# The matmuls beside of a 3x3 convolution on tiles of 128 by 64 instead of 64 by 64

### What does this kernel compute?

```python
x = x + conv3x3(sign(gn(x)), sign(L0_conv_weight))      # 64 -> 64 channels, padding 1
x = x + L1(gn(x))                                       # w_out . (gelu(h1) * h2)

def L1(x):
    h = einsum('oc,bchw->bohw', w_in, x)                # 64 -> 256 channels
    hf = rfft2(patches of 8x8 of h) * fft_params
    h = irfft2(hf)
    h = depthwise_conv3x3(h, w_dw)
    x1, x2 = split(h, 2, axis=1)
    return einsum('oc,bchw->bohw', w_out, gelu(x1) * x2)  # 128 -> 64 channels
```

### What was edited?

The weights for the rows beside become 128 rows deep, with zeros in the half that doesn't belong to the tap. Both matmuls of a column shift then read all 128 partitions of `signs`, and each writes its 64 of the 128 output partitions as before. The weights' tile grows from 576 to 768 columns.

```diff
+CONV_COLUMNS = 3 * (2 * C + 2 * C)
...
-        w_conv = sb("w_conv", [128, TAPS * C], BF16)
+        w_conv = sb("w_conv", [128, CONV_COLUMNS], BF16)
...
-        w0_sb = start_room[:, 0:TAPS * C]
+        w0_sb = start_room[:, 0:CONV_COLUMNS]
...
                 for dx in range(3):
-                    of = w_conv[:, 384 + C * dx:384 + C * dx + C]
-                    nc.tensor.matmul(bank[64:128], of[0:64], signs[0:64, row + 1:row + 1 + PAIRS, dx:dx + W],
+
+                    of = [w_conv[:, 384 + 128 * dx + C * p:384 + 128 * dx + C * p + C] for p in range(2)]
+                    nc.tensor.matmul(bank[64:128], of[0], signs[:, row + 1:row + 1 + PAIRS, dx:dx + W],
                                      start=False, stop=(dx == 2))
-                    last = nc.tensor.matmul(bank[0:64], of[64:128], signs[64:128, row - 1:row - 1 + PAIRS, dx:dx + W],
+                    last = nc.tensor.matmul(bank[0:64], of[1], signs[:, row - 1:row - 1 + PAIRS, dx:dx + W],
                                             start=False, stop=(dx == 2))
...
-    beside = np.stack([by_tap[2], by_tap[0]], 0)
+    zero = np.zeros_like(by_tap[0])
+    beside = np.stack([np.stack([by_tap[2], zero], 2), np.stack([zero, by_tap[0]], 2)], 0)
     w0 = np.concatenate([pair.transpose(0, 2, 1, 3, 4).reshape(2 * C, 6 * C),
-                         beside.transpose(0, 2, 1, 3).reshape(2 * C, 3 * C)], 1)
+                         beside.transpose(0, 2, 1, 3, 4).reshape(2 * C, 6 * C)], 1)
```

### What did one profiled run look like?

The page is one execution under the profiler, slowest core; times in us unless marked ns, Lnnn a source line. Parts: engine busy times, 40 slices in busy tenths (PEclk is TensorE's granted clock), DMA queues, the critical chain, the costliest instruction groups (busy, mean ns, idle before and its releaser), DMA issues.

```text
span 900.9 us, 18702 instructions; the slowest of 8 cores (896.9 to 900.9 us)
## 1 busy us (share of the span) xinstructions
PE 862.1 (96%) x6831; PEld 521.4 (58%) x6831; DVE 819.3 (91%) x812; ACT 695.6 (77%) x1027; POOL 720.2 (80%) x376
## 2 busy tenths in 40 slices
PE   0989999999999999999999999999999999999996
PEld 0347666565566566666656665665566666666641
DVE  0565999999999999999999999999999999989998
ACT  4777887887878887887878788777787787777762
POOL 0001699988989999899999999999898988888875
PEclk9999999999999999999999999999999999999998
DMA  9999889899899989988998998888788888888865
GB/s 189 218 213 198 204 179 209 202 209 219 192 213 208 215 196 210 217 195 198 202 214 198 206 210 198 202 182 200 164 199 194 196 202 198 204 197 202 185 154 118
DMA packets 134494, 178.13 MB, mean 198 GB/s; under 512 B 19508, under 2 KB 102020, under 8 KB 134404
## 3 DMA queue, kind: packets, MB, share of 16 engines
q1 hardware_dynamic: 134116, 176.81, 88.6%
q10 hardware_dynamic: 288, 0.13, 0.1%
HBM read 25.96 MB, written 16.78 MB: 47 GB/s over the span
## 4 chain that ended last, share of the span: by engine, by line
PE 74%; SPq 12%; DVE 7%; DMA 4%; issue 2%; ACT 1%; ACTq 0%; DVEq 0%
PE sums L926 20%; PE fresh L911 15%; PE mixed_h L888 13%; PE mixed_h L911 8%; PE side L958 5%; PE side L870 5%; SPq L383 5%; SPq L416 4%; DVE sums L1134 3%; PE fresh L852 3%; DMA band<-plane 3%; PE side L864 2%; PE fresh L844 2%; DVE mixed_h L1134 2%; SPq L388 1%
## 5 line engine op out<-in xcount | busy, mean ns | idle before, releaser
L1134 DVE SCALAR_TENSOR_TENSOR sums<-plane,w_dw_sb,sums 128x1024 f32<-128x1024 f32 (+1 forms) x558 | 593.5, 1103 | 9.9 <-ACT sums L675 2.1
L494 POOL TENSOR_TENSOR filtered<-copied_h,gains 128x1024 f32<-128x1024 f32 x121 | 284.3, 2371 | 32.0 <-ACT copied_h L637 28.7
L926 PE MATMUL sums<-band,diagonals 128*32 128x512 f32 (+2 forms) x2064 | 217.2, 560 | 5.4 <-DMA band<-plane 5.2
L911 PE MATMUL fresh<-sq,filtered 128*128 128x128 f32 x1216 | 174.2, 287 | 0.0
L911 PEld LDWEIGHTS fresh<-sq,filtered 128*128 128x128 f32 x1216 | 147.3, 191 | 45.1 <-issue 43.8
L637 ACT COPY copied_h<-mixed_h 128x1024 f32<-128x1024 f32 x121 | 121.4, 1003 | 51.2 <-PE mixed_h L888 51.1
L510 POOL TENSOR_TENSOR gate<-second,gate 128x1024 f32<-128x1024 f32 x63 | 149.2, 2368 | 8.6
L501 POOL TENSOR_TENSOR second<-product,second 128x1024 f32<-128x1024 f32 x63 | 150.1, 2383 | 3.7 <-DVE second L1134 3.7
L888 PE MATMUL mixed_h<-w_in_sb,spectra 64*128 64x256 f32 x1024 | 145.2, 402 | 0.9 <-DVE filtered L1107 0.9
L888 PEld LDWEIGHTS mixed_h<-w_in_sb,spectra 64*128 64x128 f32 x1024 | 88.3, 186 | 86.8 <-issue 79.1
L926 PEld LDWEIGHTS sums<-band,diagonals 128*32 128x32 f32 (+1 forms) x2064 | 61.6, 109 | 130.6 <-issue 126.1
(11 more groups left out here) (105 smaller groups left out, 877.6 us busy)
## 6 DMA issues: line engine op xcount, KB each, us to landing
band<-plane SPq DMA_DIRECT2D x756, 130.0 KB, 3.0
band<-plane SPq DMA_DIRECT2D x240, 129.8 KB, 2.8
X<-in_x SPq DMA_DIRECT2D x64, 256.0 KB, 6.1
result<-X SPq DMA_DIRECT2D x56, 256.0 KB, 3.9
stat_x<-in_x SPq DMA_DIRECT2D x16, 256.0 KB, 6.2
band<-in_x SPq DMA_DIRECT2D x16, 256.0 KB, 7.0
result<-X SPq DMA_DIRECT2D x14, 128.0 KB, 2.5
X<-plane SPq DMA_DIRECT2D x12, 130.0 KB, 2.4
```

The source lines that it names most:

```text
L494: nc.gpsimd.tensor_tensor(filtered[:, u % UNITS, :, :], copied_h[:, u % 2, :, :], gains[:, :].unsqueeze(1).broadcast_to([128, 4, 2 * HID]) ...
L911: last = nc.tensor.matmul(bank[:, r, :], filtered[:, u % UNITS, 2 * (r % 2) + r // 2, HID * c:HID * c + HID], to_pixels, start=True, stop= ...
L926: last = nc.tensor.matmul(rows[QUAD * g:QUAD * g + QUAD, 0:there], diagonals[0:deep, 4 * dx + g, :], copies[0:deep, g, 4 * q:4 * q + there ...
L1134: nc.vector.scalar_tensor_tensor(out=goes, in0=window(n, c, tap, row, rows), scalar=w_dw_sb[:, c, tap:tap + 1], in1=there, op0=ALU.mult, o ...
```

### How fast was the old version?

| what | value |
|---|---|
| median of 3 runs | 902.85 us |
| the profiled execution | 902.72 us, span 900.9 us on its slowest core |
| spans of the eight cores | 896.9 to 900.9 us |
| TensorE matmul busy | 862.1 us (96%) |
| VectorE busy | 819.3 us (91%) |
| GpSimd busy | 720.2 us (80%) |
| ScalarE busy | 695.6 us (77%) |
| largest DMA queue | 88.6% of 16 engines' span |
| chain that ended last | TensorE 74%, the DMA queue's issue 12%, VectorE 7%, DMA 4% |

### What was predicted before the run?

TensorE was taken to bound the kernel between 100 and 633 us. Saving 4.9 to 6.2 us, against about 0.5 us for larger weights, with two thirds of the gain surviving, gave minus 3.6 us: 899.3 us, range 896.0 to 903.0.

### Did it help?

Run time stayed within half a per cent, down by 0.4%.

| what | before | after |
|---|---|---|
| median of 7 runs each | 902.85 us | 898.87 us |
| ratio after to before | | 0.996, 95% interval 0.9946 to 0.9974 |
| the profiled execution | 902.72 us, span 900.9 us | 898.23 us, span 896.4 us |
| spans of the eight cores, mean | 899.1 us | 894.1 us |
| TensorE matmul busy | 862.1 us | 859.1 us |

The kernel is 4.0 us faster. Over 18 executions of the kernel before and 6 of the changed one the mean core took 898.5 and 894.5 us, 4.0 us less; the two profiled executions differ by 5.0 us. The matmuls beside are L855 and L857 in the changed kernel, the projection is L961, and VectorE's taps are L1137.

A forecast was written before the change was run, and what follows sets the result against it.

The forecast's parts named there:

- The saving on a step: Main loop, TensorE: one tiling entry ahead of the projection goes, 0.12 to 0.15 us in some 41 steps, 4.9 to 6.2 us.
- the pixel instructions: Pixel transform: eight instructions take 1.09 us when they come from another tiling and 0.90 when they follow their own kind.
- The two streams of 128 rows side by side: Matmuls beside: if the streams don't overlap, three pairs take 1.3 us instead of 0.75, some 35 us, ending near 936 us.
- The start: Weights grow by 98 KB, about 0.5 us at 211 GB/s, an estimate, and the sign of the weights by a third.
- VectorE's room: Between 100 and 633 us: VectorE, busy 521.33 of 533.00 us, has only 11.7 us of room over roughly 41 steps.
- What survives: Whole kernel: two thirds of the gain expected to survive VectorE and the band copies, minus 3.6 us in all.

### Why the prediction held, and where terms of it were off

The main cause of the 4.0 us is a change of TensorE's tiling that is no longer there: the convolution's last matmuls and the projection behind them now use the same tiles of 128 by 64. With quarters put back in the main loop alone, all else as changed, the kernel took 904.48 us, 1.0012 times the time before (0.9993 to 1.0031), and the usual step of the main loop went from 12.85 back to 13.00 us.

- The saving on a step. Forecast were 0.12 to 0.15 us in some 41 steps. The lower figure was read from the first pair of quarters, 0.33 us against 0.21 for the later ones; the upper one has no working behind it, and the pixel instructions named beside it (1.09 us behind another tiling, 0.90 behind their own) would have given 0.19. Measured were 0.15 us: 0.09 up to the projection's start and 0.06 inside it. Over forty steps that was 5.9 us. That it is the change of tiling, and not the tiles of 128 rows in themselves, was shown by placing the convolution's full tiles between the matmuls beside and the projection: then 128 by 64 and quarters gave the same step, 13.11 us, and 907.69 and 906.70 us. The Trainium skill, TensorEngine Tiling (Array Packing), Key Properties, says that a switch of the tiling mode makes TensorE drain; the trace agrees: the projection's first weight load came after 0.41 us of idle time behind the loads for quarters, and 0.11 us behind the loads for tiles of its own kind.
- The two streams of 128 rows side by side. The prediction named as its strongest danger that they would not overlap and cost some 35 us. They do overlap: later pairs take 0.21 us as 128 by 64 and as quarters. The Trainium skill, TensorEngine Tiling (Array Packing), Key Properties, says that tiles operate independently; the trace agrees, with the same 0.21 us.
- The start. The prediction charged 0.5 us for 98 KB more weights and a longer sign of them. This term was mis-sized: the first projection starts at 108.90 us before and 108.89 after, as a mean of eight cores, whose own starts differ by some 2 us. In the four kernels of the experiments, which load the same larger weights, it starts at 107.8 to 109.2. The transfers were priced at their share of the bandwidth as if everything waited for them; nothing of it shows a hundred microseconds later.
- VectorE's room. The prediction gave VectorE 11.7 us of room, its idle time between 100 and 633 us. That was too much: VectorE's cycle is 12.89 us, so of the 0.15 us that TensorE saves in a step 0.11 can last, 4.4 us in forty steps. Another 4.3 us of the idle time are gaps of its own that no faster TensorE removes. As TensorE runs at 12.85, VectorE falls behind, and some 0.8 us is paid back in one wait when the convolutions end (0.36 us before, 1.15 after, on one core). With the six matmuls beside left out of the main loop altogether, a further 0.62 us of each of TensorE's steps, VectorE's cycle stayed at 12.89 and the kernel took 900.82 us.
- What survives. The prediction let two thirds of the gain survive "VectorE and the band copies", without a working. In the two profiled executions 5.0 of the 5.9 us reached the mean core; over 18 executions before and 6 after it was 4.0 us (898.5 to 894.5), two thirds of 5.9, like the median of the kernel. What makes up the 1.0 us between the two was not taken apart; the mean core of single executions lay at 897.7 to 900.0 us before and 893.9 to 895.3 after. The band copies took no visible part: TensorE's waits for them in the middle stretch were 3.3 us before and 2.8 after on the slowest core.

The sum came out close, 898.87 us against 899.3, and part of that is luck. The saving was at the upper end of its bounds and the charge at the start did not show, and both errors make the forecast gain too small, 3.6 us against 4.0; the share of two thirds, which fits the measured times, was a guess.

### What carries over to other kernels?

When small matmuls of different tilings follow each other, count the changes of tiling, not only the columns: giving a matmul its neighbour's tiling can be worth filling half of its weights with zeros, as long as the columns streamed stay the same. Look for such a change in the distance from start to start and in the idle time ahead of the weight loads, not in the durations. And before cutting further, compare the cycle of the next engine, gaps included, from one instruction to the same one a step later: here it left 0.11 us a step, and a further 0.62 us a step taken from TensorE brought nothing, 900.82 us against 898.87.

### What did the runs show of the hardware?

- Each change of tiling that was measured cost 0.11 to 0.15 us: 0.12 us into quarters or into 128 by 64 from full tiles, 0.11 us from either back to full tiles, and 0.15 us from quarters into the projection (0.09 ahead of it and 0.06 in it).
- Two bfloat16 matmuls of 512 columns on tiles of 128 by 64 side by side took 0.21 us, the same as two on quarters, though each of them streams all 128 rows.
- VectorE repeats its step every 12.89 us even where nothing keeps it waiting. In the usual step 0.036 us of idle time stands ahead of each of three instructions, those that read what the instruction just before them wrote; ahead of the others there is none. On the cores with the least, VectorE's idle time is 4.3 us in forty steps, 0.11 us in each, and with TensorE's step 0.62 us shorter still it was 4.3 us on two cores.
